# Attention values in one visit of 512 columns, and the reciprocals of the softmax sums spread by one VectorE instruction

### What does this kernel compute?

```python
x = x + 0.5 * ffn(layernorm(x))          # top-1 of 8 experts, capacity 1280
x = x + attn(layernorm(x))               # has its own layer norm and residual inside
x = x + 0.5 * ffn(layernorm(x))

# attn, for each batch (s = 512, 16 heads of 64, latent of 64)
c_q, c_kv = h @ w_down_q.T, h @ w_down_kv.T
q, k, v = (c_q @ w_up_q.T), (c_kv @ w_up_k.T), (c_kv @ w_up_v.T)   # split in heads
q, k = rope(q), rope(k)
attn = softmax(q @ k.T / sqrt(64))
out = (attn @ v) @ w_out.T + x
```

### Which lines change?

Five things are changed. `values` runs once for a pair, over all 512 columns, in the next step between `turn(n, 0)` and `turn(n, 1)`. `project` moves behind `scores(n, 3)`. `recip` becomes one VectorE reciprocal that reads the 8 sums of a partition with a broadcast of 64 and writes all 512 elements of `rdx`; the tile `rden` is gone. The side work on `M_BANK` moves ahead of `values`, and its parts are dealt out to other pairs on TensorE, ScalarE, VectorE and GpSimd. In the start of the attention, some instructions of the first pair change places. Shown are the parts of the steps (the start, the loads and the GpSimd part are cut).

```diff
@@ ScalarE, pair
                 exps(n, par, 1)
                 evac(n, par, 0)
+                exps(n, par, 2)
+                if c == 2 and prep:
+                    l_hT_out(b + 1)
+                if c == 3 and route:
+                    later_rows_T(b - 1)
+                if c == 6 and prep:
+                    l_out_v(b + 1)
+                if n + 1 < STEPS:
+                    for z in range(2):
+                        high(n + 1, z)
+                evac(n, par, 1)
...
-                evac(n, par, 1)
-                exps(n, par, 2)
-                if n + 1 < STEPS:
-                    for z in range(2):
-                        high(n + 1, z)
                 exps(n, par, 3)
...
                 evac(n, par, 2)
@@ TensorE
-            def values(n, half):
+            def values(n):
...
-                pe.wait_ge(a_pTa, n * 4 + (2 * half + 2))
-                pe.wait_ge(a_pTb, n * 4 + (2 * half + 2))
-                q = slice(half * HALF, (half + 1) * HALF)
+                pe.wait_ge(a_pTa, n * 4 + 4)
+                pe.wait_ge(a_pTb, n * 4 + 4)
                 for t in range(GT):
                     for h in range(2):
-                        last = pe.matmul(ps[h * LAT:(h + 1) * LAT, O_BANK, q], ckv[:, b % 2, t, :], pT[:, par, h, t, q],
+                        last = pe.matmul(ps[h * LAT:(h + 1) * LAT, O_BANK, :], ckv[:, b % 2, t, :], pT[:, par, h, t, :],
                                          start=(t == 0), stop=(t == GT - 1))
                 last.then_inc(a_pv, 1)
@@ TensorE, pair
                     spread(n - 1, n + 1 < STEPS)
                 turn(n, 0)
                 if n >= 1:
-                    values(n - 1, 1)
-                turn(n, 1)
-                if n >= 1:
-                    project(n - 1)
-
-                scores(n, n % 2, 3)
-                if n >= 1:
-                    pe.wait_ge(a_add, n + 2)
-                if c == 2 and route:
+                    pe.wait_ge(a_bcs, n)
+                if c == 2 and prep:
+                    l_turn(b + 1, M_BANK)
+                if c == 3 and route:
                     rows_T(f, b - 1, (b - 1) % 2 * 2, M_BANK)
...
+                if n >= 1:
+                    values(n - 1)
+                turn(n, 1)
+
+                scores(n, n % 2, 3)
+                freed(n)
+                if n >= 1:
+                    project(n - 1)
                 turn(n, 2)
-                values(n, 0)
@@ VectorE
             def recip(n, par):
 
                 dve.wait_ge(a_exp, n * 8 + 8)
-                nc.vector.reciprocal(rden[:, :, :], den[:, par, :, :]).then_inc(a_recip, 1)
-                dve.wait_ge(a_recip, n + 1)
                 if n >= 1:
 
                     dve.wait_ge(a_bc, n)
-                for h in range(2):
-                    last = nc.vector.tensor_copy(
-                        rdx[:, :, h * LAT:(h + 1) * LAT],
-                        rden[:, h, :].rearrange("p (v o) -> p v o", o=1).to_broadcast([P, GT, LAT]))
-                last.then_inc(a_rden, 1)
+                nc.vector.reciprocal(
+                    rdx[:, :, :].rearrange("p v (h r) -> p h v r", r=LAT),
+                    den[:, par, :, :].rearrange("p h (v o) -> p h v o", o=1).to_broadcast([P, 2, GT, LAT])
+                ).then_inc(a_rden, 1)
@@ VectorE, pair
                 maxima(n, 1)
                 maxima(n, 2)
                 evac(n, par, 0)
+                if c == 0 and prep:
+                    l_add(b + 1)
+                    l_sums(b + 1)
+                    spreads(1, l_sum, b + 1, l_var)
...
                 if n >= 1:
                     values_out(n - 1, 1 - par)
...
                 evac(n, par, 1)
+                maxima(n, 3)
                 if n >= 1:
                     add_out(n - 1, (n - 1) // PAIRS)
...
-                maxima(n, 3)
...
                 evac(n, par, 2)
```

More of the change, by code:

```diff
@@ L139, in macaron_kernel @@
         den = sb("den", [P, 2, 2, GT])
-        rden = sb("rden", [P, 2, GT])
         xa = sb("xa", [P, SEQ])
@@ L249, in macaron_kernel @@
         a_exp = sem("a_exp")
-        a_recip = sem("a_recip")
         a_rden = sem("a_rden")
@@ L395, in _ @@
                     weights(ffn[1], n - 2)
-                if c == 0 and b < BATCH - 1:
-                    load_y(b + 1)
+                if n == 0 or c == PAIRS - 1 and b < BATCH - 2:
+                    load_y(1 if n == 0 else b + 2)
                 if c == 1 and b > 0:
@@ L563, in _ @@
                     rotate(n + 1, (n + 1) % 2)
+                if c == 0 and b < BATCH - 1:
+                    l_rsqrt(b + 1)
                 if c == 1 and b > 0:
                     rsqrt(b - 1)
-                if c == 0 and b > 1:
+                if c == 2 and b > 1:
                     slots(b - 2, b % 2 * 2)
@@ L569, in _ @@
                     scatter(f, b - 2, b % 2 * 2, range(c % 4 * 2, c % 4 * 2 + 2))
-                if c == 2 and b < BATCH - 1:
-                    l_rsqrt(b + 1)
             slots(BATCH - 2, BATCH % 2 * 2)
@@ L677, in evac @@
             def evac(n, par, v):
-                act.wait_ge(a_pv, n * 2 + 2)
+                act.wait_ge(a_pv, n + 1)
                 act.wait_ge(a_t, n * 8 + (2 * v + 5))
@@ L705, in pair @@
                 evac(n, par, 0)
+                exps(n, par, 2)
[9 more added lines that the diff above has]
+                evac(n, par, 1)
+                if c == 1 and prep:
+                    l_norm_again(b + 1)
                 if c == 2 and route:
@@ L708, in pair @@
                 if c == 3 and prep:
-                    l_norm_again(b + 1)
-                if c == 4 and prep:
                     l_norm(b + 1)
-                if c == 5 and route:
+                if c == 4 and route:
+                    x_rows(b - 1)
+                if c == 6 and route:
                     exps_of_logits(ffn[1], b - 1)
-                evac(n, par, 1)
-                exps(n, par, 2)
-                if n + 1 < STEPS:
-                    for z in range(2):
-                        high(n + 1, z)
-                exps(n, par, 3)
-                if c == 2 and route:
[L722 to L728, removed]
+                exps(n, par, 3)
                 evac(n, par, 2)
@@ L760, in _ @@
             l_norm_again(0)
-            l_norm(0)
             l_hT_out(0, S_BANK)
@@ L765, in _ @@
                 act.copy(stack[:, z, 0, :], ps[:, S_BANK + 1 + z, :]).then_inc(l_part, 1)
+            l_norm(0)
+            raw(0, 0)
             l_out_v(0, S_BANK + 3)
-            for z in range(2):
-                raw(0, z)
+            raw(0, 1)
             for z in range(2):
@@ L948, in turn @@
                     last.then_inc(a_t, 1)
-            def values(n, half):
+            def values(n):
                 par, b = n % 2, n // PAIRS
-                if n % PAIRS == 0 and half == 0:
+                if n % PAIRS == 0:
                     pe.wait_ge(l_ckv, b + 1)
-                pe.wait_ge(a_pTa, n * 4 + (2 * half + 2))
-                pe.wait_ge(a_pTb, n * 4 + (2 * half + 2))
-                q = slice(half * HALF, (half + 1) * HALF)
+                pe.wait_ge(a_pTa, n * 4 + 4)
+                pe.wait_ge(a_pTb, n * 4 + 4)
                 for t in range(GT):
                     for h in range(2):
-                        last = pe.matmul(ps[h * LAT:(h + 1) * LAT, O_BANK, q], ckv[:, b % 2, t, :], pT[:, par, h, t, q],
+                        last = pe.matmul(ps[h * LAT:(h + 1) * LAT, O_BANK, :], ckv[:, b % 2, t, :], pT[:, par, h, t, :],
                                          start=(t == 0), stop=(t == GT - 1))
@@ L989, in freed @@
                 prep, route = b < BATCH - 1, b > 0
-                if c == 2 and route:
+                if c == 2 and prep:
+                    pe.wait_ge(l_hT, b + 2)
+                if c == 3 and route:
                     pe.wait_ge(ffn[1].xnT, b)
-                if c == 3 and route:
+                if c == 4 and prep:
+                    pe.wait_ge(l_parts, b + 1)
+                if c == 5 and route:
                     pe.wait_ge(ffn[1].logit, b)
[L994 to L997, removed]
                 if c == 6 and prep:
@@ L1009, in pair @@
                 scores(n, n % 2, 0)
-                if n >= 1:
-                    freed(n - 1)
                 if n + 1 < STEPS:
@@ L1024, in pair @@
                 if n >= 1:
-                    values(n - 1, 1)
-                turn(n, 1)
-                if n >= 1:
-                    project(n - 1)
-                scores(n, n % 2, 3)
-                if n >= 1:
-                    pe.wait_ge(a_add, n + 2)
-                if c == 2 and route:
+                    pe.wait_ge(a_bcs, n)
+                if c == 2 and prep:
+                    l_turn(b + 1, M_BANK)
+                if c == 3 and route:
                     rows_T(f, b - 1, (b - 1) % 2 * 2, M_BANK)
-                if c == 3 and route:
+                if c == 4 and prep:
+                    l_down(b + 1, M_BANK)
+                if c == 5 and route:
```

(44 more changed lines are left out.)

### Where does the old version spend its time?

One profiled execution on the slowest core, in us unless ns is written; L12 is line 12 of the kernel. 1 busy time (PEld: TensorE's weight loads), 2 busy tenths in 40 slices (PEclk: granted clock), 3 DMA queues, 4 the chain that ended last, 5 costly groups with the idle time before them and its releaser, 6 DMA issues.

```text
span 2343.5 us, 46238 instructions
## 1 busy us (share of the span) xinstructions
PE 2190.0 (93%) x16254; PEld 1588.6 (68%) x16254; DVE 1593.6 (68%) x3152; ACT 1549.5 (66%) x3729; POOL 1711.0 (73%) x1698
## 2 busy tenths in 40 slices
PE   4489689999999999999999999999999999997697
PEld 4389556666666666666666666666666666665696
DVE  7556356777777777777777777777777776765464
ACT  4223267777777777777777777778777878775232
POOL 5736467878787878787878787878787878775355
PEclk9999889999999999999999999999999999999799
DMA  8355212111212121212121212121212121211242
GB/s 265 124 179 170 74 55 63 51 55 47 64 46 64 46 64 46 64 46 64 48 64 50 62 51 64 46 69 42 68 42 69 42 68 42 64 44 39 102 150 84
DMA packets 99061, 169.72 MB, mean 72 GB/s; under 512 B 17296, under 2 KB 35088, under 8 KB 98512
## 3 DMA queue, kind: packets, MB, share of 16 engines
q1 hardware_dynamic: 88592, 143.54, 19.1%
q0 software_dynamic: 10240, 23.22, 2.8%
HBM read 36.38 MB, written 47.48 MB: 36 GB/s over the span
## 4 chain that ended last, share of the span: by engine, by line
PE 81%; POOL 3%; DVE 2%; ACT 1%; issue 1%; DMA 1%; SPq 0%; DVEq 0%; ACTq 0%; POOLq 0%
PE ps L961 19%; PE ps L946 19%; PE ps L933 18%; PE ps L918 7%; PE ps L982 5%; PE ps L974 3%; PE ps L855 3%; PE ps L840 2%; POOL ql L518 1%; PE ps L896 1%; PE ps L882 1%; PE ps L798 1%; ACT probs L673 0%; PE ps L825 0%; PE ps L791 0%
## 5 line engine op out<-in xcount | busy, mean ns | idle before, releaser
L1312 DVE TENSOR_REDUCE negmax<-ps 128x2 f32<-128x1024 f32 x512 | 614.0, 1220 | 238.3 <-PE ps L933 236.7
L673 ACT ACTIVATE probs<-ps,negmax 128x512 f32<-128x512 f32 x1024 | 696.6, 688 | 84.7 <-DVE negmax L1312 82.5
L946 PE MATMUL ps<-ident,probs 128*128 128x128 f32 x4096 | 542.2, 276 | 4.3 <-DVE x L1345 1.8
L946 PEld LDWEIGHTS ps<-ident,probs 128*128 128x128 f32 x4096 | 460.1, 141 | 95.3 <-ACT arena L681 50.4
L503 POOL TENSOR_TENSOR qk<-rope_t,rope 128x512 f32<-128x512 f32 x255 | 326.5, 1283 | 257.5 <-ACT rope_t L659 236.1
L961 PE MATMUL ps<-arena,ckv 128*64 128x256 f32 x4096 | 498.6, 386 | 0.9 <-DVE arena L1319 0.9
L1319 DVE COPY arena<-ps 128x512 f32<-128x512 f32 x512 | 352.7, 689 | 96.8 <-PE ps L946 96.4
L961 PEld LDWEIGHTS ps<-arena,ckv 128*64 128x64 f32 x4096 | 271.6, 137 | 154.4 <-issue 42.6
L518 POOL TENSOR_TENSOR ql<-qk,qh 128x512 fp32r<-128x512 f32 x255 | 328.0, 1307 | 51.2 <-ACT qh L666 50.6
L681 ACT COPY arena<-ps 128x512 f32<-128x512 f32 x512 | 303.3, 592 | 76.7 <-PE ps L946 76.7
L513 POOL TENSOR_TENSOR qk<-qk,rope_t 128x512 f32<-128x512 f32 x255 | 325.9, 1278 | 36.9 <-POOL rope_t L508 0.5
(11 more groups left out here) (146 smaller groups left out, 2733.0 us busy)
## 6 DMA issues: line engine op xcount, KB each, us to landing
rope_t<-rope_t SPq DMA_DIRECT2D x512, 128.0 KB, 2.0
stack<-parts SPq DMA_DIRECT2D x60, 256.0 KB, 4.0
slot_rows<-zeros SPq DMA_DIRECT2D x8, 1290.0 KB, 8.4
arena<-slot_rows SPq DMA_DIRECT2D x16, 516.0 KB, 5.2
slot_rows<-zeros SPq DMA_DIRECT2D x1, 5200.0 KB, 21.1
arena<-slot_rows SPq DMA_DIRECT2D x16, 260.0 KB, 3.9
expert_rows<-zeros SPq DMA_DIRECT2D x16, 256.0 KB, 2.9
w1s<-in_w SPq DMA_DIRECT2D x16, 256.0 KB, 3.6
```

The source lines that it names most:

```text
L673: act.activation(probs[:, v % 2 * 2 + h, :], ps[:, S_BANK + v % 2 * 2 + h, :], ACT.Exp, bias=negmax[:, v % 2, h:h + 1], accum_out=den[:, p ...
L946: last = pe.transpose(ps[:, T_BANK + h, c * P:(c + 1) * P], probs[:, v % 2 * 2 + h, c * P:(c + 1) * P], ident[:, :])
L1312: nc.vector.tensor_reduce(negmax[:, v % 2, :], ps[:, S_BANK + v % 2 * 2:S_BANK + v % 2 * 2 + 2, :], AX, ALU.max, negate=True).then_inc(a_m ...
```

### How long did it take before?

| | |
|---|---|
| median of 3 runs | 2345.71 us (2344.58 to 2346.96) |
| profiled execution | 2345.44 us, span 2343.5 us |
| TensorE matmul busy | 2190.0 us (93%) |
| VectorE busy | 1593.6 us (68%) |
| ScalarE busy | 1549.5 us (66%) |
| GpSimd busy | 1711.0 us (73%) |
| share of TensorE in the chain that ended last | 81% |

### What happened to the run time?

The edit cost 14.8% of the run time.

The changed kernel takes 2693.40 us (median of 4 runs, 2687.19 to 2697.16) against 2346.34 us before: ratio 1.148 (95% interval 1.145 to 1.150), slower by 347 us.

A forecast was written before the change was run, and what follows sets the result against it. The prediction took TensorE to bound the attention, busy 1804.37 of 1810 us. It summed 2346 + 237 for waits on the reciprocal - 26 for the single values visit = 2557 us, range 2390 to 2705.

The forecast's parts named there:

- The cost of an element: In VectorE's one-instruction reciprocal of 512 elements: 6.1 ns each, taken from short instructions, so 3.3 us in all.
- three figures for one reciprocal: For VectorE's 512-element reciprocal: 3.75, 6.1 or 8.5 ns an element, giving 2.1, 3.3 or 4.5 us.
- The wait: TensorE waiting for the reciprocal in every pair: 1.9 us each beyond the hidden part, 237 us over 127 pairs.
- The maxima behind the reciprocal: On VectorE after the reciprocal: they come as late, but the long values visit covers them.
- The values in one visit: On TensorE, one values visit a pair instead of two: 0.2 us saved a pair, 26 us over 128 pairs.
- the new dealing out: Side work dealt out to other pairs: shifts waits of engines with room to spare, put at nothing.
- The centre: Whole kernel: 2557 us, with the reciprocal taken at 3.3 us; slower given a chance of 0.85.
- The upper end: Whole kernel: range ends at 2705 us; a reciprocal of 4.5 us was put at 2710 us.

### Why was the prediction right, and the term that it left out?

**The main cause.** One VectorE reciprocal over 512 broadcast elements takes 3343 ns, where a reciprocal of 8 elements (193 ns) and two copies of 256 did the same work in about 0.87 us. TensorE sets the end of the attention and needs the result in every one of 128 steps. With the old reciprocals put back, and all the rest of the change kept, the kernel took 2344.0 us, the same as before (ratio 0.9995, 0.9986 to 1.0005). The long reciprocal alone, put into the kernel before, took 2679.7 us (one run). The changed kernel's 347 us are 248 us of TensorE waiting for the reciprocal and 124 us of lower TensorE clock after these waits, less about 24 us that the single visit of the values saves.

**The cost of an element: right, with some luck.** The prediction had three figures for one reciprocal, all from instructions of 4 and 8 elements: 3.75, 6.1 and 8.5 ns. It took the middle one, which gives 3.3 us for 512, and gave no reason for it. The runs have 6.25 ns for each further element, (3343 - 193) / 504. The short instructions left the figure open by more than a factor of two, and a range from the lowest of them nearly to the highest held the truth. That it is the operation and not the broadcast was shown by a copy with the same reads and writes, which took 757 ns. The Trainium skill, page "VectorE: DVE Perf Modes", section "First, the fixed hardware budget", says that the reciprocal runs as an iterative divide with a repeat count of 8 while a plain add needs one slice. The trace agrees in direction: 3343 ns for the reciprocal beside the 757 ns of the copy, 4.4 times as long.

**The wait: right.** Before, 1.5 us lay between the start of the reciprocal and its first use. The prediction counted 1.4 us of the new length as hidden and the rest as a wait of TensorE: 1.9 us a step, 237 us in all. Measured: 1.88 us in one step, and 247.6 us idle before the spread over the whole run. The maxima behind the reciprocal cost TensorE nothing more, as forecast: its other waits in the attention were 0.9 us together.

**The clock: left out, 124 us.** The sum charged each wait at its own length only. In the trace, 13 of 22 waits in a row were followed by a stretch at 1.2 GHz instead of 2.4, in which TensorE was busy and slow; over the attention the granted clock was 0.94, where it had been 1.00. As an estimate from that row, 0.06 x 2150 us = 129 us of full-speed work were lost. Seven matmuls put into each wait, with a result that nobody reads, brought the clock back to 1.00 and the time from 2693.4 to 2569.6 us, with the reciprocal as long and the spread as late as before. So the cause of these 124 us is that TensorE stood still, not that anything else was late. Why the clock fell after some waits and not after others of the same length stays open. The Trainium skill, page "TensorE: Matmul & The Clock Gate", section "HAM oscillation — how this bites in real kernels", describes a kernel in which DMA waits of about 3 to 5 us make the clock fall, so that the work behind them runs cold. The trace agrees in kind but not in the length of the wait: here waits of 1.9 us were followed by 0.50 in 13 of 22 cases, and by none in the run in which the waits were filled.

**The values in one visit: 26 us of gain forecast, about 24 us found, under the long reciprocal.** With the clock kept up the time was 223 us above the time before (2569.6 against 2346.3), while TensorE lost 248 us to the reciprocal; the difference, about 24 us, was saved elsewhere. This is a subtraction; the single visit was not run by itself. TensorE's busy time fits it: with the old reciprocals put back it was busy 19.5 us less in 1740 us of the attention (1716.5 against 1736.0). The prediction also put the new dealing out at nothing. That holds in the changed kernel, where TensorE's waits beside the long one were 0.9 us. It does not hold without the long wait: with the old reciprocals put back, TensorE's waits rose from 3.2 to 22.0 us in that stretch, 15.7 of them at the transposes of the probabilities (`turn`), for ScalarE's copy of them, and the gain was gone. In the trace, ScalarE's casts then wait 157.6 us for GpSimd (10.2 us before, 0.3 us in the changed kernel), with that copy behind them in ScalarE's order. That this order is the cause is read from the trace; another order of ScalarE was not tried.

**Why the range held and the centre missed.** The centre, 2557 us, is nearly the time of the run in which the clock was kept up (2569.6 us): the terms that the sum had were close. The 124 us of clock moved the real time to 12 us below the upper end of the range, 2705 us. The upper end was priced as a slower reciprocal, so that the range held is luck in part.

### What carries over to other kernels?

The instruction that merged the reciprocal with a broadcast paid for the reciprocal once for each output element: 3343 ns for 512, where a copy with the same broadcast took 757 ns and 8 reciprocals 193 ns. So compute few elements first and spread them by a copy. A wait on an engine that sets the end must be charged with its length and with what TensorE's clock loses behind it; here a wait of 1.9 us cost about half as much again (248 + 124 us). A saving on a full engine shows in the time only where the other engines' results come early enough for the shorter order: compare its waits by name as well as its busy time. Here the 19.5 us of saved work came out as 18.8 us of waits once the reciprocal was short.

### What did the runs show of the hardware that was not expected?

A wait of 1.9 us in a step of about 17 us is enough to lose the full clock, but not each time: after waits of nearly equal length (1.87 to 2.14 us) TensorE ran on at 1.00 in 9 of 22 cases and at 0.50 in 13. And more work made the kernel faster: 889 added matmuls took 124 us off it.
